# Order of the W2 splits in block 0 of an attention and feed-forward layer

### What is the reference?

```python
q = x @ Wq.T + pe
out = attention over the 8 heads with q as queries, keys and values   # softmax twice
o1 = layer_norm(x + out @ Wfc.T, g1, be1)
ffn = relu(o1 @ W1.T + b1) @ W2.T + b2
return layer_norm(o1 + ffn, g2, be2)
```

### Which lines change?

In block 0's first eight steps ScalarE does `hidden` before `high_w2` instead of after it; in step 6 and 7 `hidden_high` too comes before `high_w2`. VectorE does `low_w2` at the end of its work for a step of block 1's attention chain (behind `x_scale`, `x_low`, `scores_shift`, `e_parts`, `xbar_out`) instead of at the step's beginning; in step 7 it thereby comes behind the drain. TensorE's `ffn2` waits for the W2 pair that it uses instead of for all eight, and block 2's scores move from step 9 to step 11 in block 0.

```diff
@@ ScalarE
-                    if early:
-                        high_w2(W2_ORDER[j])
-                    elif g < NJ * NB:
+                    if not early and g < NJ * NB:
                         hidden(g)
...
                         hidden(g)
                     if NK <= g < NJ * NB:
                         hidden_high(g)
+                    if early:
+                        high_w2(W2_ORDER[j])
@@ VectorE
                     g = NJ * b + j
-                    if first and j < NK:
-                        low_w2(W2_ORDER[j])
                     if j == 0 and not first:
...
                             o1_low(n)
+                    if first and j < NK:
+                        low_w2(W2_ORDER[j])
@@ TensorE, ffn2
                 if h == 1:
-                    te.wait_ge(w2hi_ready, 2 * NK)
-                    te.wait_ge(w2lo_ready, 2 * NK)
+                    te.wait_ge(w2hi_ready, 2 * (W2_ORDER.index(pair) + 1))
+                    te.wait_ge(w2lo_ready, 2 * (W2_ORDER.index(pair) + 1))
@@ TensorE, block_steps
-                    if front and n + 1 < NB and at(9, 9):
+                    if front and n + 1 < NB and at(9, 11):
                         scores(n + 1, slot)
```

### What does the profiler show before the change?

One profiled execution on the slowest core, in us unless ns is written; L12 is line 12 of the kernel. 1 busy time (PEld: TensorE's weight loads), 2 busy tenths in 40 slices (PEclk: granted clock), 3 DMA queues, 4 the chain that ended last, 5 costly groups with the idle time before them and its releaser, 6 DMA issues.

```text
span 1405.5 us, 32119 instructions
## 1 busy us (share of the span) xinstructions
PE 1360.0 (97%) x13314; PEld 1195.8 (85%) x13314; DVE 1149.2 (82%) x2382; ACT 644.2 (46%) x1050; POOL 87.6 (6%) x121
## 2 busy tenths in 40 slices
PE   6889999999999999999999999999999999999996
PEld 6647888888888888888888888888888888888885
DVE  6768788797988879788887978878798887878775
ACT  6645444544444454444444444454453545434342
POOL 0441000000000000000000000000000000000000
PEclk9999999999999999999999999999999999999998
DMA  9203122220223213022220302222040220301100
GB/s 353 91 1 64 32 64 61 48 62 17 67 58 64 61 38 57 32 64 61 64 61 21 74 31 64 61 57 68 2 94 31 64 62 17 76 2 21 41 31 31
DMA packets 134561, 79.67 MB, mean 57 GB/s; under 512 B 122384, under 2 KB 124176, under 8 KB 130448
## 3 DMA queue, kind: packets, MB, share of 16 engines
q1 hardware_dynamic: 133984, 77.35, 21.8%
q10 hardware_dynamic: 432, 0.27, 0.1%
HBM read 30.42 MB, written 16.78 MB: 34 GB/s over the span
## 4 chain that ended last, share of the span: by engine, by line
PE 76%; DVE 16%; issue 4%; ACT 3%; DMA 0%; DVEq 0%; ACTq 0%; POOL 0%; POOLq 0%
PE hps L1097 36%; PE macc L1127 11%; PE macc L1129 11%; PE macc L1128 11%; DVE hlo L703 3%; DVE o1b L713 2%; PE macc L1108 1%; DVE hf L694 1%; PE aux L1016 1%; ACT hhi L430 1%; PE aux L1064 1%; PE aux L1054 1%; DVE o1b L740 1%; DVE o1b L743 1%; DVE o1b L750 1%
## 5 line engine op out<-in xcount | busy, mean ns | idle before, releaser
L1097 PE MATMUL hps<-oT,w1hi 128*128 128x256 f16 x4080 | 683.2, 273 | 5.7 <-ACT hf L421 5.7
L1097 PE MATMUL hps<-oT,w1lo 128*128 128x256 f16 x2040 | 556.7, 273 | 0.0
L1127 PE MATMUL macc<-w,hhi 128*128 128x256 f16 x1736 | 473.0, 272 | 4.1 <-DVE hlo L703 2.1
L1129 PE MATMUL macc<-w,hlo 128*128 128x256 f16 x1736 | 473.1, 273 | 0.0
L1128 PE MATMUL macc<-w,hhi 128*128 128x256 f16 x1736 | 473.1, 273 | 0.0
L1097 PEld LDWEIGHTS hps<-oT,w1hi 128*128 128x128 f16 x4080 | 399.5, 98 | 57.2 <-ACT hf L421 7.4
L430 ACT ACTIVATE hhi<-hf 128x896 f16<-128x896 f32 x248 | 235.6, 950 | 440.2 <-DVE hf L695 256.0
L703 DVE TENSOR_TENSOR hlo<-hf,hhi 128x896 f16<-128x896 f32 x248 | 269.3, 1086 | 1.9 <-issue 1.1
L419 ACT ACTIVATE hf<-hps,b1S,cc 128x256 f32<-128x256 f32 x256 | 143.7, 561 | 270.1 <-PE hps L1097 255.9
L693 DVE TENSOR_TENSOR hf<-hf 128x256 f32<-128x256 f32 x248 | 104.6, 422 | 189.0 <-ACT hf L421 188.8
L1097 PEld LDWEIGHTS hps<-oT,w1lo 128*128 128x128 f16 x2040 | 199.8, 98 | 23.2
(11 more groups left out here) (210 smaller groups left out, 1037.9 us busy)
## 6 DMA issues: line engine op xcount, KB each, us to landing
xb<-in_x SPq DMA_DIRECT2D x16, 1024.0 KB, 5.0
out_y<-o1b SPq DMA_DIRECT2D x15, 1024.0 KB, 3.9
w<-in_w1T SPq DMA_DIRECT2D x4, 1024.0 KB, 14.2
o1b<-in_w2T SPq DMA_DIRECT2D x2, 1024.0 KB, 16.3
peb<-in_pe_parts SPq DMA_DIRECT2D x48, 32.0 KB, 4.5
w1lo<-in_wqT SPq DMA_DIRECT2D x1, 1024.0 KB, 8.3
w1lo<-in_wfc SPq DMA_DIRECT2D x1, 1024.0 KB, 10.6
oT<-in_w2T SPq DMA_DIRECT2D x1, 1024.0 KB, 13.8
```

The costliest lines, as they stand in the source:

```text
L1097: mm = te.matmul(hidden_[:, q], w[:, c, cols_], oT[:, slot, o, 2 * half_:2 * half_ + 2, c], start=(k == 0), stop=(k == 3 * NC - 1))
L1127: te.matmul(out_, hhi[:, s, a], w2[:, pair, 0, m], start=(pair == 0 and i % 2 == 0), stop=False)
L1129: mm = te.matmul(out_, hlo[:, s, a], w2[:, pair, 0, m], start=False, stop=(pair == NK - 1 and i in (1, 3, 5, 6)))
```

### How long did it take before?

| | before |
|---|---|
| median of 3 (lowest to highest) | 1408.84 us (1407.34 to 1409.11) |
| the profiled execution | 1407.25 us, span 1405.5 us |
| busy: TensorE, VectorE, ScalarE, GpSimd | 97%, 82%, 46%, 6% |
| TensorE busy in 60 to 80, 80 to 100, 100 to 120, 120 to 140 us | 13.39, 16.56, 19.60, 17.78 us |
| granted clock in the same stretches | 0.91, 0.83, 1.00, 1.00 |
| VectorE busy in 120 to 140, 140 to 160 us | 20.00, 14.36 us |
| high values of one W2 pair on ScalarE (L461, L466) | 0.71 and 1.36 us |
| low values of one W2 pair on VectorE (L803, L806) | 0.75 and 1.55 us |
| eight f32 products of one step (L1108), at 84.51 and at 107.33 us | 6.40 and 3.60 us |

### Faster or slower?

About level: a run takes 0.34% more time than it did.

The changed kernel takes 1413.70 us (median of 13 runs, 1409.82 to 1415.23) against 1409.03 us for the kernel before (13 runs): the ratio is 1.0034, with a 95% interval of 1.0026 to 1.0042, so it is slower by 4.7 us.

A forecast was written before the change was run, and what follows sets the result against it. From about 130 us TensorE is always busy, so only its waits in block 0 count. Delays of 1.1 + 0.94 + 0.7 = 2.8 us, with about 1 us possible for clock, led to 1412.3 us, range 1407.0 to 1416.0.

The forecast's parts named there:

- The wait behind the drain: Join of the halves: ScalarE copies the last pair's high values only behind hhi; step 9's hlo ready about 129.2 us against 126.8.
- The sum behind it: TensorE from step 9: product 1.1 us later, scores 0.94 us, next step 0.7 us; 2.8 us slower in all.
- The gain of the first half: Block 0, first half: x's high values about 2.9 us earlier, e's parts and TensorE's weighted sum about 2.3 us earlier.
- The start of the drain: TensorE between the halves: macc product behind 1.94 us of idle starts at about 119.2 us, drain before at 121.4 us.
- The clock: TensorE behind its wait at step 9: a short stretch at 1.2 GHz would add about 1 us.
- The strongest other way: Eight f32 products that took 6.40 us come at 2.4 GHz, taking back 2.8 us and giving 1408.8 us; not slower.

### Why was the prediction right in its direction and near in its size, with two terms wrong?

The forecast was slower, 1412.3 us, range 1407.0 to 1416.0; measured were 1413.70 us against 1409.03 us. That the number came so near is in part luck: two terms that were wrong by 2.0 and 3.65 us pull against each other, as shown below. Unless another is named, times of the kernel before are from a second profile of it, which up to block 0 runs like that of the changed kernel.

**The main cause.** From the combination of step 6 to hlo of step 9 VectorE works almost without a break, and TensorE waits for both ends of that chain (the drain and hlo). The drain empties the accumulator between the two halves of block 0, and hlo is the low part of the hidden values that step 9's W2 product needs. The change starts the chain 4.34 us earlier and makes it 8.07 us longer, 21.70 us instead of 13.63. The three terms are 3.65 us of sharing with GpSimd's last sums, 2.30 us for a second W2 split that now stands in the chain, and 2.13 us in which VectorE waits for ScalarE's high values behind the drain. So hlo of step 9 comes 3.73 us later, step 9's product on TensorE 2.50 us later, and the span is 3.9 us longer. With GpSimd's sums of the last two W2 pairs left out the changed kernel took 1410.36 us. With the last pair's split back ahead of the drain it took 1411.85 us. With the sums out and the last two pairs' splits at their old places, the chain was 13.62 us long and the kernel took 1404.21 us against 1408.22 us for the kernel before beside it (ratio 0.9974). Whether the kernel before would gain too with these sums left out was not run; there they were over before the chain began (109.29 and 112.08 us in its first profile).

**The wait behind the drain: right.** The prediction said that ScalarE copies the last pair's high values only behind hhi (the high part of step 9's hidden values), which waits for the combination behind the drain, so that VectorE stands still and then does split, attention sum and hlo. That is what the trace shows, and its size was right: by the prediction's numbers the chain grows by 2.3 + 2.4 = 4.7 us, and the split and the idle time measured 2.30 + 2.13 = 4.43 us. The kernel before with this part of the change alone took 1412.88 us. With only GpSimd's late sums taken out of the changed kernel, TensorE waited 1.93 us at the drain and 4.71 us at step 9, where the prediction had 1.94 and about 4.9 us.

**The sum behind it: terms mis-sized.** Predicted were 1.1 us for the later product of step 9, 0.94 us for the scores still to do and 0.7 us in the next step, 2.8 us in all. They measured 2.50, 0.80 and 0.54 us, 3.84 us in all. The first is larger because hlo came 3.73 us later and not 2.4.

**The gain of the first half: right in mechanism, mis-sized.** Predicted was that everything up to the drain comes 2.3 us earlier. Up to the combination of step 6 it came 4.34 us earlier. Moving the split of the first pair gave 3.3 us (x's scale at 60.95 instead of 64.24 us in profiles with the same start), near the 2.9 us predicted. The 1.4 us more come from x's scale itself, 0.85 us long instead of 2.20: before, two of its small operations ran beside GpSimd's sums (L580 1.12 us instead of 0.17, L584 0.58 instead of 0.17), and the change moved them out of each other's way. A sum and L580 in the kernel before, and L580 in the changed one:

```profile
64.46 1.26 POOL L350 TENSOR_TENSOR w<-oT 128x512 f32<-128x512 f32 x1 [9.90 <-DVE w L806]
...
64.64 1.12 DVE L580 TENSOR_SCALAR xsc<-xpw 128x4 uint32<-128x4 uint32 x1
...
61.36 0.17 DVE L580 TENSOR_SCALAR xsc<-xpw 128x4 uint32<-128x4 uint32 x1
```

The prediction had kept the old durations, and it let 0.6 us of its 2.9 be lost on the way to e's parts, which didn't happen: TensorE's weighted sum, the first operation on them, started 4.90 us earlier (81.91 against 86.81 us). Behind it 0.57 us were lost again, where the eight f32 products, in part at 1.2 GHz, took 6.23 us instead of 5.66.

**The start of the drain: wrong.** Predicted was that the first macc product of the second half starts 2.3 us earlier, with 1.94 us of idle as before. It started 0.7 us earlier (123.48 against 124.17 us), with 5.59 us of idle. The step that failed is the one that carried the gain unchanged from step 6 to the drain. GpSimd's last sums wait for the split of step 5, which the change put at the end of that step. That moved the sums from a place where VectorE had idle time to 108.65 to 117.56 us, beside the combination, the residual and the low values of x, which took 3.65 us longer. With those sums left out the residual fell from 2.29 to 1.22 us and the low values from 4.14 to 2.73 us.

The two wrong terms, 2.0 us too little gain and 3.65 us of sharing that the prediction put at nothing, partly cancel: hlo of step 9 came 3.73 us later and not 2.4. This is the luck in the number.

The Trainium skill, in "SBUF — State Buffer", section "Who interferes with whom", says that a VectorE instruction with two SBUF inputs contends with a GpSimd instruction that reads SBUF, and that VectorE's `tensor_scalar` can do so in its two-port modes. The traces agree with the first: the residual and the low values of x read two SBUF tensors. L580 is a `tensor_scalar` and was slow beside a sum, 1.12 us instead of 0.17; in which mode it ran no trace here shows.

**The clock: right in kind, in another place.** Predicted was about 1 us for a stretch at 1.2 GHz behind the wait at step 9. In the changed kernel the stretch stood behind the drain's 5.59 us of idle, where it cost next to nothing, since TensorE then waited 2.00 us more for hlo all the same. With GpSimd's late sums out it stood where it was predicted, behind 4.71 us of idle at step 9, and cost 1.4 us (6.35 us from step to step instead of 4.91). In the kernel before with the last pair's split moved behind the drain it cost 2.1 us (6.99 us). In the kernel with the sums out and the last pair back the two steps behind the drain lay 6.57 us apart. Of these 1.7 us about 1.2 count, by the estimate that step 9 would else have waited for hlo, over at 126.92 us. That is part of the reason why this kernel's median of 1408.65 us is no gain although its chain ended 2.5 us earlier than before (125.84 against 128.34 us); the rest is open.

**The strongest other way: not what happened.** It was that the eight f32 products that had run at 1.2 GHz come at 2.4 GHz. In the changed kernel they took 6.23 us, behind 4.32 us of idle, where 6.40 us had stood in the first profile of the kernel before and 5.66 us in the second.

### What carries over to other kernels?

When work is taken off the front of a loop and put at its end, find the next unbroken chain of that engine and count what now falls into it: a gain ahead of the chain is given back if the chain grows by more. Then look at what the moved operation releases on another engine, here GpSimd's sums, and at which of the first engine's operations they will run beside. Keep the reordering for the steps ahead of the chain and leave those inside it as they were: here that turned 4.7 us of loss into 3.7 us of gain, in a kernel that also left the last two sums out; what a complete kernel would gain wasn't measured. As the sums are ordered it can't simply have both: the seventh pair's split stood at 108.00 us there, and in the changed kernel the sums that this split needs ran only from 108.65 to 112.3 us, because they wait for the split of step 5.

### What did the runs show of the hardware that was not expected?

- VectorE and GpSimd slow each other on elementwise work in SBUF. The residual on 128x1024 f32 took 1.22 us alone and 2.29 us beside GpSimd's sums, the low values of x 2.74 and 4.14 us, and GpSimd's own 128x256 sums 0.72 us alone and 0.91 to 1.71 us there. ScalarE's copy of 128x1280 took 1.35 us in either case (1.34 us at 113.98 us, beside the sums).
- The stretch at 1.2 GHz ahead of block 0 is longer or shorter in one and the same kernel: the granted clock from 40 to 50 us was 0.78 and then 1.00 in one profile and 0.50 in the other. The W1 copy behind it started at 51.05 us in the first profile of the kernel before and at 55.30 us in the second, and between 54.76 and 56.16 us in those of six other kernels. By step 11 only 2.7 us of that difference were left (137.91 against 140.58 us). Two single profiles of one kernel can so differ, at one instruction, by nearly as much as the 4.7 us of this change.
- Whether a wait of TensorE costs more than its own length depends on what follows. After 4.06, 4.69, 4.71, 5.59 and 7.70 us of idle the macc products took 0.42 us instead of 0.27, from at most 0.4 us after their start; where TensorE had to wait for hlo behind them anyway, that cost next to nothing. The Trainium skill tells of this in "TensorE: Matmul & The Clock Gate", section "HAM oscillation — how this bites in real kernels": idle gaps of TensorE bring its clock back to the lower level; the traces agree. After 1.94 us of idle in the kernel before they stayed at 0.27 us, but in the kernel with two pairs put back the products took 0.42 us from 0.8 us after the end of a wait of 2.13 us.
